# Masked softmax attention over a graph: the probabilities of two tiles of four turned by DMA instead of TensorE

## The chip, the cores and the metric

The kernel runs on one core of a Trainium2 chip. The metric is device time in microseconds. Before the change it ran in 1118.65 us (median of 3 runs, 1117.63 to 1120.09).

## The reference

```python
anchor_adj = jnp.einsum('md,de,ne->mn', x, weight, input)   # x, input: (6144, 128); weight: (128, 128)
scores = jnp.where(adj > 0, anchor_adj, -2**32 + 1)         # adj: (6144, 6144) int32, sparse, with diagonal
atten = jax.nn.softmax(scores / 0.07, axis=1)
x = _layernorm(x + atten @ input, axis=-1)                  # eps 1e-5
```

Everything is float32. The low temperature makes exact scores necessary, so the kernel carries most operands as two f16 halves, a high and a low one, and forms a product from three matmuls (high x high, high x low, low x high).

## The kernel before

The 6144 rows of x are 12 groups of 4 tiles of 128 rows. For each group the 6144 columns are taken in thirds of 2048. A group and a third make a unit; there are 36. Within a unit the masked scores of 4 tiles x 2048 columns are made, turned into probabilities, transposed, and multiplied by the values; an online softmax (peaks, `shrink`) joins the three thirds.

The order of the work is written out by hand on every engine, as loops over a turn or step t. A unit has 16 steps of 128 columns. At step t each engine does its part of several pipelines that are offset against each other:

- TensorE (PE): `turn_p(t)` (L345) transposes the step's 4 blocks of 128 x 128 f32 probabilities into one PSUM bank of a ring of three (`T`); `scores_of(t + 20)` (L368 to L370) makes 512 columns of scores of one tile in `S`, two steps to a pair; `product(s)` (L382 to L384) adds three matmuls of the step three behind to `O`. `products_at` gives steps 15 and 0 of a unit two such products and steps 1 and 2 none, since O has a single bank, which is copied out in between. `turn_back` (L352) transposes O once a unit, and `turn_x` and `product_of_x` prepare the next group.
- ScalarE (ACT): `split_high(t)` (L454) writes the transposed probabilities as f16, `pT_high`; `exponentials(n)` (L442) runs once in four steps over a tile's 2048 columns in place, reading and writing `scores`.
- VectorE (DVE): `add_mask(pair)` (L559), every second step, adds the mask to 1024 scores from PSUM, writes them to `scores` and keeps the row maximum; `split_low(t)` (L581) writes the remainder `pT_low`. Once a unit it merges O into `acc`; once a group `finish(g, k)` makes y = acc / total + x and its statistics (L624, L629, L633) at the steps k = 7 to 12 of the unit after the group.
- GpSimd (POOL): `make_mask(n)` (L252, L254) turns the int32 adj of one tile and third, 128 x 2048, into 0 or -2^100 in two instructions. It waits until DVE has used the mask of four tiles before. Once a group, `normalize(g - 1)` (L269 to L272) stands in front of mask n = 12g + 10: it waits for the statistics, then makes the rows of the output.
- SyncE (SP): issues every DMA, in order. `load_adj(n)` (L213) waits until the load three before has been clamped by POOL. `store(g - 2)` (L218) stands ahead of load 12g + 1.

In `split_high`, `split_low` and `product` the pair of f16 tiles lies in a ring of `P_RING` = 4 steps; each waits by `pv_done` for the product that used its place. All four tiles pass from exp to product through PE, PSUM, ACT and DVE:

```python
for i in range(TILES):
    last = nc.tensor.transpose(b[:, i * P:(i + 1) * P], scores[:, U % 2, i, k * P:(k + 1) * P], ident[:])
```

Of the kernel before, what the change touches and what calls it, by code (L numbers as in the profile page):

```python
# [5 lines left out]
P = 128  # L6
# [31 lines left out]
def build(nc, x, adj, inp, weight, out):  # L38
# [22 lines left out]
    P_RING, ADJ_RING, X_RING = 4, 3, 3  # L61
# [5 lines left out]
    with ctx:  # L67
# [59 lines left out]
        def o_at(t):  # L127
            return (t - 4) // STEPS - 1 if t % STEPS == 4 and 1 <= t // STEPS <= UNITS else None
# [5 lines left out]
        def q_at(t):  # L134
            g = (t + 25) // 48
            return g if (t + 25) % 48 == 0 and 1 <= g < GROUPS else None
# [46 lines left out]
        exp_done, high_ready, low_ready = sem("exp_done"), sem("high_ready"), sem("low_ready")  # L183
        pv_done, oT_ready, merged = sem("pv_done"), sem("oT_ready"), sem("merged")
# [11 lines left out]

        block = ctx.enter_context(nc.Block())

        @block.sync
        def _(sp):  # L200
            def load_x(g):
                if g >= X_RING:
                    sp.wait_ge(y_ready, TILES * (g - X_RING + 1))
                rows = x[g * TILES * P:(g + 1) * TILES * P, :].rearrange("(t p) d -> p t d", p=P)
                sp.dma_start(x_res[:, g % X_RING], rows).then_inc(xres_in[g % X_RING], 16)

            def load_adj(n):
                if n >= ADJ_RING:
                    sp.wait_ge(clamped, n - ADJ_RING + 1)
                U, i = divmod(n, TILES)  # L210
                g, h = divmod(U, THIRDS)
                rows = adj[(g * TILES + i) * P:(g * TILES + i + 1) * P, h * COLS:(h + 1) * COLS]
                sp.dma_start(adj_sb[:, n % ADJ_RING], rows).then_inc(adj_in[n % ADJ_RING], 16)  # L213

            def store(g):
                sp.wait_ge(out_ready, TILES * (g + 1))
                rows = out[g * TILES * P:(g + 1) * TILES * P, :].rearrange("(t p) d -> p t d", p=P)
                sp.dma_start(rows, o_sb[:]).then_inc(stored, 16)  # L218
# [6 lines left out]
            for n in range(N_TILES):  # L225
# [5 lines left out]
                load_adj(n)  # L231
            store(GROUPS - 2)
            for i in range(0, TILES, 2):
                sp.wait_ge(last_ready, i + 2)
                rows = out[((GROUPS - 1) * TILES + i) * P:((GROUPS - 1) * TILES + i + 2) * P, :]
                sp.dma_start(rows.rearrange("(t p) d -> p t d", p=P), o_sb[:, i:i + 2]).then_inc(stored, 16)
# [3 lines left out]
        def _(pool):  # L240
# [40 lines left out]
            for n in range(N_TILES):  # L281
# [5 lines left out]
                make_mask(n)  # L287
# [3 lines left out]
        def _(pe):  # L291
# [435 lines left out]
```

## Time and profile before

| | |
|---|---|
| median of 3 runs | 1118.65 us |
| profiled execution | 1118.63 us |
| its span | 1116.8 us |
| PE busy | 1056.5 us (95%) |
| DVE busy | 904.2 us (81%) |
| ACT busy | 673.2 us (60%) |
| POOL busy | 616.0 us (55%) |
| DMA, mean share of 16 engines | 42.5% on SP's queue, 160.51 MB |

The span runs from the first to the last instruction in the trace; the execution's own time has 1.8 us around it. A matmul's end is modelled, so that the record of a 512-column product is 0.38 us long while the next one starts 0.22 us later: what a matmul costs on PE is the distance between starts.

### The profile page before, as it was taken

To read this page: it belongs to the slowest core of one execution; us is meant where nothing else is said; L and a number is where in the kernel's file an instruction comes from. 1 tells how busy PE (TensorE), PEld (TensorE's weight loads), DVE (VectorE), ACT (ScalarE), POOL (GpSimd) and SP (SyncE) were. 2 spreads that over 40 slices of the span, in tenths; PEclk is the share of its full clock that TensorE was granted. 3 is DMA by queue.
4 is the path that set the end of the run, shared out by engine and by line. 5 is a ranking of instruction groups with operands and counts; after the bars stand their busy time and mean duration, and the time that the engine had idled before them with its cause. 6 is when DMAs were issued, how large, how long until landed. Compare 5 with 4: busy or idle time off the path is not lost.

```text
span 1116.8 us, 17641 instructions
## 1 busy us (share of the span) xinstructions
PE 1056.5 (95%) x6078; PEld 640.4 (57%) x6078; DVE 904.2 (81%) x1785; ACT 673.2 (60%) x971; POOL 616.0 (55%) x411
## 2 busy tenths in 40 slices
PE   2799999999999999999999999999999999999996
PEld 1355655555566566556556565555556655655664
DVE  7887787788788788888779778778878878887875
ACT  2666665666656666566666666566665666656663
POOL 4854547556556554654753754755655655465420
PEclk9999999999999999999999999999999999999999
DMA  9644434443443533542643643444344353354100
GB/s 305 211 145 158 151 117 160 161 151 126 158 150 122 199 128 108 200 151 79 220 140 109 207 149 117 161 161 151 127 161 148 123 199 130 106 189 152 43 6 10
DMA packets 39882, 161.64 MB, mean 145 GB/s; under 512 B 2800, under 2 KB 21360, under 8 KB 21360
## 3 DMA queue, kind: packets, MB, share of 16 engines
q1 hardware_dynamic: 39792, 160.51, 42.5%
q8 instruction: 48, 0.79, 0.3%
q14 instruction: 42, 0.34, 0.1%
HBM read 157.35 MB, written 3.15 MB: 144 GB/s over the span
## 4 chain that ended last, share of the span: by engine, by line
PE 78%; issue 9%; DVE 7%; ACT 4%; DMA 1%; SPq 0%; ACTq 0%; POOLq 0%; DVEq 0%; POOL 0%
PE T L345 18%; PE O L382 10%; PE O L384 10%; PE O L383 10%; PE S L370 9%; PE S L369 9%; PE S L368 9%; DVE pT_low L581 2%; PE T L352 2%; ACT pT_high L454 2%; DVE scores L559 1%; ACT oT L460 1%; DVE v_low L533 1%; DVE total L604 1%; PE T L329 1%
## 5 line engine op out<-in xcount | busy, mean ns | idle before, releaser
L454 ACT ACTIVATE pT_high<-T 128x512 f16<-128x512 f32 x576 | 333.3, 596 | 387.2 <-PE T L345 387.1
L581 DVE SCALAR_TENSOR_TENSOR pT_low<-T,pT_high 128x512 f16<-128x512 f32 x576 | 390.1, 688 | 190.3 <-ACT pT_high L454 180.1
L252 POOL TENSOR_SCALAR mask<-adj_sb 128x2048 bf16<-128x2048 int32 x144 | 273.8, 1901 | 313.0 <-DVE peak L559 299.4
L345 PEld LDWEIGHTS T<-ident,scores 128*128 128x128 f32 x2304 | 286.7, 141 | 117.6 <-DVE pT_low L581 5.8
L345 PE MATMUL T<-ident,scores 128*128 128x128 f32 x2304 | 346.5, 273 | 2.5 <-ACT scores L442 1.3
L442 ACT ACTIVATE scores<-scores,nbias,e_row 128x2048 f32<-128x2048 f32 x144 | 301.6, 2094 | 10.9 <-DVE nbias L569 10.9
L254 POOL TENSOR_SCALAR mask<-mask 128x2048 bf16<-128x2048 bf16 x144 | 275.3, 1911 | 12.0
L368 PE MATMUL S<-kT,qT_high 128*128 128x512 f16 x576 | 219.7, 381 | 0.0
L369 PE MATMUL S<-kT,qT_high 128*128 128x512 f16 x576 | 219.6, 381 | 0.0
L370 PE MATMUL S<-kT,qT_low 128*128 128x512 f16 x576 | 219.5, 381 | 0.0
L382 PE MATMUL O<-pT_high,v_high 128*128 128x512 f16 x576 | 218.3, 379 | 0.5 <-ACT oT L460 0.4
L384 PE MATMUL O<-pT_high,v_low 128*128 128x512 f16 x576 | 218.3, 379 | 0.0
L383 PE MATMUL O<-pT_low,v_high 128*128 128x512 f16 x576 | 218.3, 379 | 0.0
L559 DVE CUSTOM_DVE_ANT_0 scores<-S,mask,half_peak 128x1024 f32<-128x1024 f32 x144 | 183.5, 1274 | 0.9 <-PE S L370 0.6
L559 DVE CUSTOM_DVE_ANT_0 scores<-S,mask,peak 128x1024 f32<-128x1024 f32 x96 | 122.2, 1273 | 0.0
L370 PEld LDWEIGHTS S<-kT,qT_low 128*128 128x128 f16 x576 | 56.6, 98 | 68.8 <-issue 1.6
L384 PEld LDWEIGHTS O<-pT_high,v_low 128*128 128x128 f16 x576 | 56.4, 98 | 68.0
L382 PEld LDWEIGHTS O<-pT_high,v_high 128*128 128x128 f16 x576 | 56.4, 98 | 67.0 <-DVE pT_low L581 0.7
L383 PEld LDWEIGHTS O<-pT_low,v_high 128*128 128x128 f16 x576 | 56.4, 98 | 65.9
L269 POOL TENSOR_SCALAR rstd<-meanvar 128x4 f32<-128x4 f32 x11 | 2.2, 199 | 114.0 <-DVE meanvar L633 114.0
L369 PEld LDWEIGHTS S<-kT,qT_high 128*128 128x128 f16 x576 | 56.7, 98 | 12.1 <-issue 4.5
L559 DVE CUSTOM_DVE_ANT_0 scores<-S,mask 128x1024 f32<-128x1024 f32 x48 | 58.3, 1215 | 3.2 <-POOL mask L254 1.8
(75 smaller groups left out, 547.6 us busy)
## 6 DMA issues: line engine op xcount, KB each, us to landing
adj_sb<-in_adj_dram SPq DMA_DIRECT2D x144, 1024.0 KB, 4.9
x_res<-in_x_dram SPq DMA_DIRECT2D x12, 256.0 KB, 5.4
out_dram<-o_sb SPq DMA_DIRECT2D x11, 256.0 KB, 2.2
scores<-in_L_gnn_input_dram SPq DMA_DIRECT2D x3, 768.0 KB, 7.9
scores<-in_L_gnn_input_dram SPq DMA_DIRECT2D x1, 512.0 KB, 8.4
scores<-in_L_gnn_input_dram SPq DMA_DIRECT2D x1, 256.0 KB, 6.4
out_dram<-o_sb SPq DMA_DIRECT2D x2, 128.0 KB, 1.8
w_sb<-in_L_gnn_weight_dram SPq DMA_DIRECT2D x1, 64.0 KB, 1.9
```

Of the source, the lines that this page charges most:

```text
L254: nc.gpsimd.tensor_scalar(m, m, BIG, -BIG, ALU.mult, ALU.add).then_inc(mask_ready, 1)
L345: last = nc.tensor.transpose(b[:, i * P:(i + 1) * P], scores[:, U % 2, i, k * P:(k + 1) * P], ident[:])
L368: nc.tensor.matmul(b, qT[0][:, g % 2, rows], kT[:, 0, cols], start=True, stop=False)
L369: nc.tensor.matmul(b, qT[0][:, g % 2, rows], kT[:, 1, cols], start=False, stop=False)
L370: last = nc.tensor.matmul(b, qT[1][:, g % 2, rows], kT[:, 0, cols], start=False, stop=True)
L382: nc.tensor.matmul(O[:], v[0][:, n], pT[0][:, s % P_RING], start=(j == 0), stop=False)
L383: nc.tensor.matmul(O[:], v[0][:, n], pT[1][:, s % P_RING], start=False, stop=False)
L384: nc.tensor.matmul(O[:], v[1][:, n], pT[0][:, s % P_RING], start=False, stop=(j == STEPS - 1)).then_inc(pv_done, 1)
L442: nc.scalar.activation(p, p, ACT.Exp, bias=nbias[:, U % 2, i:i + 1], scale=e_row[:, U // THIRDS % 2, i:i + 1], accum_out=sums[:, U % 3, i: ...
L454: nc.scalar.activation(pT[0][:, t % P_RING], bank("p", t)[:], ACT.Copy, scale=PROB_SHIFT).then_inc(high_ready, 1)
L559: nc.vector.tensor_tensor_reduce(out=scores[:, U % 2, i, cols], in0=S[pair % 2][:], in1=mask[:, i, cols], scale=1.0, scalar=before, op0=AL ...
L581: nc.vector.scalar_tensor_tensor(out=pT[1][:, t % P_RING], in0=bank("p", t)[:], scalar=PROB_SHIFT, in1=pT[0][:, t % P_RING], op0=ALU.mult, ...
```

## The change

The probabilities of tiles 0 and 1 of a unit no longer go through PE. They are split in row layout: `split_rows_high` on ACT and `split_rows_low` on DVE write f16 high and low rows (`rows`, 128 x 2 x 512) for a chunk C of four steps, from `scores` in SBUF. SP then transposes each of the two with one DMA of 256 KB (`turn_rows(C)`) into the places of tiles 0 and 1 in `pT`. `pT` is now a ring of three chunks of four steps (`P_RING`), `rows` a ring of two (`ROW_RING`). Tiles 2 and 3 stay on PE: `turn_p` does two steps of these two tiles at once (`AT_ONCE` = 2), so four transposes every second step, and the splits of the PSUM bank handle two steps in one instruction of 128 x 512. A product waits for its chunk's two DMAs, and so do the splits that write to a place of `rows` again.

Masks and adj come in halves of 1024 columns: twice as many loads, ring of 5 halves in place of 3 wholes, and twice as many mask instructions. POOL waits for the first four parts of `v_low` before the masks of tile 1. `merge`, `turn_back`, `finish` and the next group's q move two steps later.

```diff
@@ -58,7 +58,15 @@
...
     K_EARLY = 4
-    P_RING, ADJ_RING, X_RING = 4, 3, 3
+    P_RING, ROW_RING, ADJ_RING, X_RING = 3, 2, 5, 3
+    BY_DMA = 2
+    BY_PE = TILES - BY_DMA
+    BLOCKS = CH // P
+    AT_ONCE = BLOCKS // BY_PE
+    HALF = COLS // 2
     K_EDGES = (0, 12, 24, 36, 44, 48)
@@ -75,9 +83,10 @@
...
         scores = sb("scores", [P, 2, TILES, COLS], f32)
-        adj_sb = sb("adj_sb", [P, ADJ_RING, COLS], i32)
-        mask = sb("mask", [P, TILES, COLS], bf16)
-        pT = [sb(f"pT_{h}", [P, P_RING, CH], f16) for h in ("high", "low")]
+        adj_sb = sb("adj_sb", [P, ADJ_RING, HALF], i32)
+        mask = sb("mask", [P, 2 * TILES, HALF], bf16)
+        rows = [sb(f"rows_{h}", [P, ROW_RING, BY_DMA, CH], f16) for h in ("high", "low")]
+        pT = [sb(f"pT_{h}", [P, P_RING, TILES, BLOCKS, P], f16) for h in ("high", "low")]
         oT = sb("oT", [P, TILES * P], f32)
@@ -194,6 +205,10 @@
...
+        def rows_are_turned(eng, C):
+            eng.wait_ge(dma_turned[C % P_RING], 32 * (C // P_RING + 1))
         block = ctx.enter_context(nc.Block())
@@ -201,21 +216,32 @@
...
-            def load_adj(n):
-                if n >= ADJ_RING:
-                    sp.wait_ge(clamped, n - ADJ_RING + 1)
...
+            def load_adj(m):
+                if m >= ADJ_RING:
+                    sp.wait_ge(clamped, m - ADJ_RING + 1)
+                n, part = divmod(m, 2)
                 U, i = divmod(n, TILES)
                 g, h = divmod(U, THIRDS)
-                rows = adj[(g * TILES + i) * P:(g * TILES + i + 1) * P, h * COLS:(h + 1) * COLS]
-                sp.dma_start(adj_sb[:, n % ADJ_RING], rows).then_inc(adj_in[n % ADJ_RING], 16)
+                at = h * COLS + part * HALF
+                sp.dma_start(adj_sb[:, m % ADJ_RING],
+                             adj[(g * TILES + i) * P:(g * TILES + i + 1) * P, at:at + HALF]).then_inc(adj_in[m % ADJ_RING], 16)
+            def turn_rows(C):
+                wait(sp, pv_done, BLOCKS * (C - P_RING + 1))
+                to = [pT[h][:, C % P_RING, 0:BY_DMA].rearrange("p t b q -> p (t b) q") for h in range(2)]
+                of = [rows[h][:, C % ROW_RING].rearrange("p t c -> p (t c)") for h in range(2)]
+                sp.wait_ge(row_high_ready, C + 1)
+                sp.dma_start(to[0], of[0], transpose=True).then_inc(dma_turned[C % P_RING], 16)
+                sp.wait_ge(row_low_ready, C + 1)
+                sp.dma_start(to[1], of[1], transpose=True).then_inc(dma_turned[C % P_RING], 16)
@@ -228,12 +254,17 @@
...
                     store(g - 2)
-                load_adj(n)
+                load_adj(2 * n)
+                load_adj(2 * n + 1)
+                if n >= 8:
+                    turn_rows(n - 8)
+            for C in range(N_TILES - 8, N_TILES):
+                turn_rows(C)
             store(GROUPS - 2)
...
             sp.wait_ge(stored, 16 * (GROUPS + 1))
@@ -245,13 +276,13 @@
...
-            def make_mask(n):
-                pool.wait_ge(adj_in[n % ADJ_RING], 16 * (n // ADJ_RING + 1))
-                wait(pool, s_used, 2 * (n - TILES) + 2)
-                m = mask[:, n % TILES]
-                nc.gpsimd.tensor_scalar(m, adj_sb[:, n % ADJ_RING], 1.0, 0.0, ALU.min, ALU.max).then_inc(clamped, 1)
-                pool.wait_ge(clamped, n + 1)
-                nc.gpsimd.tensor_scalar(m, m, BIG, -BIG, ALU.mult, ALU.add).then_inc(mask_ready, 1)
+            def make_mask(m):
+                pool.wait_ge(adj_in[m % ADJ_RING], 16 * (m // ADJ_RING + 1))
+                wait(pool, s_used, m - 2 * TILES + 1)
+                half_mask = mask[:, m % (2 * TILES)]
+                nc.gpsimd.tensor_scalar(half_mask, adj_sb[:, m % ADJ_RING], 1.0, 0.0, ALU.min, ALU.max).then_inc(clamped, 1)
+                pool.wait_ge(clamped, m + 1)
+                nc.gpsimd.tensor_scalar(half_mask, half_mask, BIG, -BIG, ALU.mult, ALU.add).then_inc(mask_ready, 1)
@@ -284,7 +315,10 @@
...
                     normalize(g - 1)
-                make_mask(n)
+                if n == 1:
+                    pool.wait_ge(v_low, K_EARLY)
+                make_mask(2 * n)
+                make_mask(2 * n + 1)
             root_variance(GROUPS - 1)
@@ -336,13 +370,16 @@
...
-            def turn_p(t):
-                U, k = divmod(t, STEPS)
-                b = take_bank("p", t)
+            def turn_p(turn):
+                U, k = divmod(turn * AT_ONCE, STEPS)
+                b = take_bank("p", turn)
                 if k == 0:
                     pe.wait_ge(exp_done, TILES * (U + 1))
-                for i in range(TILES):
-                    last = nc.tensor.transpose(b[:, i * P:(i + 1) * P], scores[:, U % 2, i, k * P:(k + 1) * P], ident[:])
+                for i in range(BY_PE):
+                    for j in range(AT_ONCE):
+                        at = (i * AT_ONCE + j) * P
+                        last = nc.tensor.transpose(b[:, at:at + P], scores[:, U % 2, BY_DMA + i, (k + j) * P:(k + j + 1) * P],
+                                                   ident[:])
                 last.then_inc(turned, 1)
@@ -373,15 +410,19 @@
...
                 U, j = divmod(s, STEPS)
-                pe.wait_ge(low_ready, s + 1)
+                C, b = divmod(s, BLOCKS)
+                pe.wait_ge(low_ready, s // AT_ONCE + 1)
+                if b == 0:
+                    rows_are_turned(pe, C)
                 if j == 0:
...
                 n = U % THIRDS * STEPS + j
-                nc.tensor.matmul(O[:], v[0][:, n], pT[0][:, s % P_RING], start=(j == 0), stop=False)
-                nc.tensor.matmul(O[:], v[0][:, n], pT[1][:, s % P_RING], start=False, stop=False)
-                nc.tensor.matmul(O[:], v[1][:, n], pT[0][:, s % P_RING], start=False, stop=(j == STEPS - 1)).then_inc(pv_done, 1)
+                high, low = (pT[h][:, C % P_RING, :, b] for h in range(2))
+                nc.tensor.matmul(O[:], v[0][:, n], high, start=(j == 0), stop=False)
+                nc.tensor.matmul(O[:], v[0][:, n], low, start=False, stop=False)
+                nc.tensor.matmul(O[:], v[1][:, n], high, start=False, stop=(j == STEPS - 1)).then_inc(pv_done, 1)
@@ -448,10 +489,21 @@
...
-            def split_high(t):
-                act.wait_ge(turned, turn_of["p", t] + 1)
-                wait(act, pv_done, t - P_RING + 1)
-                nc.scalar.activation(pT[0][:, t % P_RING], bank("p", t)[:], ACT.Copy, scale=PROB_SHIFT).then_inc(high_ready, 1)
+            def split_high(turn):
+                C, b = divmod(turn * AT_ONCE, BLOCKS)
+                act.wait_ge(turned, turn_of["p", turn] + 1)
+                wait(act, pv_done, AT_ONCE * (turn + 1) - P_RING * BLOCKS)
+                nc.scalar.activation(pT[0][:, C % P_RING, BY_DMA:TILES, b:b + AT_ONCE].rearrange("p t b q -> p t (b q)"),
+                                     bank("p", turn)[:, 0:BY_PE * AT_ONCE * P].rearrange("p (t c) -> p t c", t=BY_PE),
+                                     ACT.Copy, scale=PROB_SHIFT).then_inc(high_ready, 1)
+            def split_rows_high(C):
+                U, j = divmod(C, CHUNKS)
+                act.wait_ge(exp_done, TILES * U + BY_DMA)
+                if C >= ROW_RING:
+                    rows_are_turned(act, C - ROW_RING)
+                nc.scalar.activation(rows[0][:, C % ROW_RING], scores[:, U % 2, 0:BY_DMA, j * CH:(j + 1) * CH],
+                                     ACT.Copy, scale=PROB_SHIFT).then_inc(row_high_ready, 1)
@@ -486,6 +538,9 @@
...
                         shrinks(n // TILES)
+                C, late = divmod(t + 9, 4)
+                if late == 0 and 0 <= C < N_TILES:
+                    split_rows_high(C)
@@ -575,11 +630,24 @@
...
-            def split_low(t):
-                dve.wait_ge(high_ready, t + 1)
-                wait(dve, pv_done, t - P_RING + 1)
-                nc.vector.scalar_tensor_tensor(out=pT[1][:, t % P_RING], in0=bank("p", t)[:], scalar=PROB_SHIFT,
-                                               in1=pT[0][:, t % P_RING], op0=ALU.mult, op1=ALU.subtract).then_inc(low_ready, 1)
+            def split_low(turn):
+                C, b = divmod(turn * AT_ONCE, BLOCKS)
+                dve.wait_ge(high_ready, turn + 1)
+                wait(dve, pv_done, AT_ONCE * (turn + 1) - P_RING * BLOCKS)
+                high, low = (pT[h][:, C % P_RING, BY_DMA:TILES, b:b + AT_ONCE].rearrange("p t b q -> p t (b q)")
+                             for h in range(2))
+                nc.vector.scalar_tensor_tensor(
+                    out=low, in0=bank("p", turn)[:, 0:BY_PE * AT_ONCE * P].rearrange("p (t c) -> p t c", t=BY_PE),
+                    scalar=PROB_SHIFT, in1=high, op0=ALU.mult, op1=ALU.subtract).then_inc(low_ready, 1)
+            def split_rows_low(C):
+                U, j = divmod(C, CHUNKS)
+                dve.wait_ge(row_high_ready, C + 1)
+                if C >= ROW_RING:
+                    rows_are_turned(dve, C - ROW_RING)
+                nc.vector.scalar_tensor_tensor(
+                    out=rows[1][:, C % ROW_RING], in0=scores[:, U % 2, 0:BY_DMA, j * CH:(j + 1) * CH], scalar=PROB_SHIFT,
+                    in1=rows[0][:, C % ROW_RING], op0=ALU.mult, op1=ALU.subtract).then_inc(row_low_ready, 1)
@@ -615,20 +683,20 @@
...
             def finish(g, k):
-                if k == 7:
+                if k == 9:
                     steps.reach(marks["rtotal"])
...
                     dve.wait_ge(merged, THIRDS * (g + 1))
-                if 7 <= k < 7 + TILES:
-                    i = k - 7
+                if 9 <= k < 9 + TILES:
+                    i = k - 9
...
-                if 8 <= k < 8 + TILES:
-                    i = k - 8
+                if 10 <= k < 10 + TILES:
+                    i = k - 10
...
-                if 9 <= k < 9 + TILES:
-                    i = k - 9
+                if 11 <= k < 11 + TILES:
+                    i = k - 11
@@ -675,8 +743,11 @@
...
                     v_low_part(late_k_at(t + 2))
-                if 0 <= t < TURNS:
-                    split_low(t)
+                if 0 <= t < TURNS and t % AT_ONCE == 0:
+                    split_low(t // AT_ONCE)
+                C, late = divmod(t + 7, 4)
+                if late == 0 and 0 <= C < N_TILES:
+                    split_rows_low(C)
                 if scored and pair % 2 == 1:
@@ -694,7 +765,7 @@
...
                             reciprocal_sums(U // THIRDS)
-                    if k == 5:
+                    if k == 7:
                         merge(U)
...
```

The remaining places of the diff adapt the turns to `AT_ONCE` (T's ring, the loops over t), move o_at to step 6, q_at by two steps and LAST by two, add the semaphores, rename a variable in `load_x` and `store`, and let `add_mask` wait for its own half mask.

On SP, the queue of DMAs; before, in the middle of the program (adj_sb is a load of adj, out_dram a store):

```order
L213 DMA adj_sb<-in_adj_dram 128x2048 [waits clamped] x7
L218 DMA out_dram<-o_sb 128x4x128 [waits out_ready]
L213 DMA adj_sb<-in_adj_dram 128x2048 [waits clamped] x5
L205 DMA x_res<-in_x_dram 128x4x128 [waits y_ready]
L213 DMA adj_sb<-in_adj_dram 128x2048 [waits clamped] x7
```

and after, around a store:

```order
L229 DMA adj_sb<-in_adj_dram 128x1024 [waits clamped] x2
L237 DMA_TRANSPOSE pT_high<-rows_high 128x8x128 [waits row_high_ready,pv_done]
L239 DMA_TRANSPOSE pT_low<-rows_low 128x8x128 [waits row_low_ready]
L244 DMA out_dram<-o_sb 128x4x128 [waits out_ready]
L229 DMA adj_sb<-in_adj_dram 128x1024 [waits clamped] x2
L237 DMA_TRANSPOSE pT_high<-rows_high 128x8x128 [waits row_high_ready,pv_done]
```

Between two pairs of loads of adj there are now two transposing DMAs, and they stand behind the loads' wait for `clamped`, which POOL signals, and behind the store's wait for `out_ready`.

On DVE, the same stretch of a unit (ISA is `add_mask`, S to scores); before:

```order
L581 SCALAR_TENSOR_TENSOR pT_low<-T,pT_high 128x512 [waits pv_done,high_ready]
L569 TENSOR_SCALAR nbias<-peak,ne_row 128x1 [waits exp_done,s_used]
L581 SCALAR_TENSOR_TENSOR pT_low<-T,pT_high 128x512 [waits pv_done,high_ready]
L559 ISA scores,half_peak<-S,mask 128x1024 [waits mask_ready,s_ready]
L559 ISA half_peak 128x1
L581 SCALAR_TENSOR_TENSOR pT_low<-T,pT_high 128x512 [waits pv_done,high_ready] x2
L559 ISA scores,peak<-S,mask,half_peak 128x1024 [waits s_used,s_ready]
```

and after:

```order
L639 SCALAR_TENSOR_TENSOR pT_low<-T,pT_high 128x2x256 [waits pv_done,high_ready]
L624 TENSOR_SCALAR nbias<-peak,ne_row 128x1 [waits exp_done,s_used]
L648 SCALAR_TENSOR_TENSOR rows_low<-scores,rows_high 128x1024 [waits dma_turned1,row_high_ready]
L614 ISA scores,half_peak<-S,mask 128x1024 [waits mask_ready,s_ready]
L614 ISA half_peak 128x1
L639 SCALAR_TENSOR_TENSOR pT_low<-T,pT_high 128x2x256 [waits pv_done,high_ready]
L614 ISA scores,peak<-S,mask,half_peak 128x1024 [waits s_used,mask_ready,s_ready]
```

Of four pT_low of a chunk two are left, each over two steps of two tiles, and one rows_low of 1024 columns has come ahead of the next mask.

On ACT, around a copy of O; before:

```order
L460 COPY oT<-O 128x512 [waits turned,pv_done]
L442 ACTIVATE scores,sums<-scores,nbias,e_row 128x2048 [waits total_ready,e_ready,bias_ready]
L454 ACTIVATE pT_high<-T 128x512 [waits pv_done,turned] x4
L442 ACTIVATE scores,sums<-scores,nbias,e_row 128x2048 [waits bias_ready]
```

and after:

```order
L512 COPY oT<-O 128x512 [waits turned,pv_done]
L483 ACTIVATE scores,sums<-scores,nbias,e_row 128x2048 [waits total_ready,e_ready,bias_ready]
L496 ACTIVATE pT_high<-T 128x2x256 [waits pv_done,turned]
L505 ACTIVATE rows_high<-scores 128x1024 [waits dma_turned0,exp_done]
L496 ACTIVATE pT_high<-T 128x2x256 [waits pv_done,turned]
L483 ACTIVATE scores,sums<-scores,nbias,e_row 128x2048 [waits bias_ready]
```

A rows_high, which waits for the turn of the chunk two before it (`dma_turned`), stands between pT_high of PSUM banks; everything behind it on ACT waits too.

## Rows read from the trace of the kernel before

**Rows 1.** The page, part 1: busy us, share, instructions of each engine.

```profile
PE 1056.5 (95%) x6078; PEld 640.4 (57%) x6078; DVE 904.2 (81%) x1785; ACT 673.2 (60%) x971; POOL 616.0 (55%) x411
```

**Rows 2.** Windows: PE, PEld, DVE, ACT, POOL busy, then clock, DMA share, GB/s.

```profile
200.00:496.00 296.00, 290.06 (x1671) 176.09 (x1669) 242.18 (x483) 182.17 (x265) 170.87 (x111) 1.00 0.44 149
```

**Rows 3.** Timeline of PE, two stretches: start us, length, line, tiles.

```profile
411.88 0.60 PE L345 MATMUL T<-ident,scores 128*128 128x128 f32 x4
...
414.26 0.60 PE L345 MATMUL T<-ident,scores 128*128 128x128 f32 x4
...
415.35 0.60 PE L345 MATMUL T<-ident,scores 128*128 128x128 f32 x4
...
434.97 0.60 PE L345 MATMUL T<-ident,scores 128*128 128x128 f32 x4
435.40 0.38 PE L368 MATMUL S<-kT,qT_high 128*128 128x512 f16 x1
```

**Rows 4.** Chain of waits: start us, length, the turn back of two units.

```profile
655.58 0.66 PE T L352 x4
...
743.98 0.66 PE T L352 x4
```

**Rows 5.** The page, part 5: the costly groups that the change touches.

```profile
L454 ACT ACTIVATE pT_high<-T 128x512 f16<-128x512 f32 x576 | 333.3, 596 | 387.2 <-PE T L345 387.1
L581 DVE SCALAR_TENSOR_TENSOR pT_low<-T,pT_high 128x512 f16<-128x512 f32 x576 | 390.1, 688 | 190.3 <-ACT pT_high L454 180.1
L252 POOL TENSOR_SCALAR mask<-adj_sb 128x2048 bf16<-128x2048 int32 x144 | 273.8, 1901 | 313.0 <-DVE peak L559 299.4
...
L442 ACT ACTIVATE scores<-scores,nbias,e_row 128x2048 f32<-128x2048 f32 x144 | 301.6, 2094 | 10.9 <-DVE nbias L569 10.9
```

**Rows 6.** The line of v_low, then timelines of DVE and POOL.

```profile
L533 DVE SCALAR_TENSOR_TENSOR v_low<-scores,k_scale,v_high x12: 745/1262/2372, 20.2 to 70.4; 128x512 f16<-128x512 f32 x12
...
20.24 4.47 DVE L533 SCALAR_TENSOR_TENSOR v_low<-scores,k_scale,v_high 128x512 f16<-128x512 f32 x2 [0.86 <-ACT v_high L416]
...
45.01 1.04 DVE L533 SCALAR_TENSOR_TENSOR v_low<-scores,k_scale,v_high 128x512 f16<-128x512 f32 x1
...
45.59 2.22 POOL L254 TENSOR_SCALAR mask<-mask 128x2048 bf16<-128x2048 bf16 x1
```

**Rows 7.** Timelines of DVE and POOL where a group is normalized.

```profile
435.97 0.17 DVE L633 BATCH_NORM_AGGREGATE meanvar<-bn 128x2 f32<-128x6 f32 x1
...
436.23 0.20 POOL L269 TENSOR_SCALAR rstd<-meanvar 128x4 f32<-128x4 f32 x1 [10.39 <-DVE meanvar L633]
...
440.78 1.89 POOL L252 TENSOR_SCALAR mask<-adj_sb 128x2048 bf16<-128x2048 int32 x1
```

**Rows 8.** Waits of SP's queue: us in total, times, longest; then its timeline.

```profile
SPq L213 <- POOL mask L252: 797.5, 141, 8.6
SPq L218 <- POOL o_sb L272: 191.6, 11, 25.8
...
442.70 0.33 SPq L213 DMA_DIRECT2D adj_sb<-in_adj_dram  x1
```

**Rows 9.** The page, parts 3 and 6: queue and DMA issues, us to landing.

```profile
q1 hardware_dynamic: 39792, 160.51, 42.5%
...
adj_sb<-in_adj_dram SPq DMA_DIRECT2D x144, 1024.0 KB, 4.9
x_res<-in_x_dram SPq DMA_DIRECT2D x12, 256.0 KB, 5.4
out_dram<-o_sb SPq DMA_DIRECT2D x11, 256.0 KB, 2.2
```

More of the change, by code:

```diff
@@ L127, in o_at @@
         def o_at(t):
-            return (t - 4) // STEPS - 1 if t % STEPS == 4 and 1 <= t // STEPS <= UNITS else None
+            return (t - 6) // STEPS - 1 if t % STEPS == 6 and 1 <= t // STEPS <= UNITS else None
         def x_at(t):
@@ L134, in q_at @@
         def q_at(t):
-            g = (t + 25) // 48
-            return g if (t + 25) % 48 == 0 and 1 <= g < GROUPS else None
+            g = (t + 23) // 48
+            return g if (t + 23) % 48 == 0 and 1 <= g < GROUPS else None
         def rows_at(t):
@@ L183, in build @@
         exp_done, high_ready, low_ready = sem("exp_done"), sem("high_ready"), sem("low_ready")
+        row_high_ready, row_low_ready = sem("row_high_ready"), sem("row_low_ready")
+        dma_turned = [sem(f"dma_turned{j}") for j in range(P_RING)]
         pv_done, oT_ready, merged = sem("pv_done"), sem("oT_ready"), sem("merged")
@@ L203, in load_x @@
                     sp.wait_ge(y_ready, TILES * (g - X_RING + 1))
[L204 to L209 removed]
+                of = x[g * TILES * P:(g + 1) * TILES * P, :].rearrange("(t p) d -> p t d", p=P)
+                sp.dma_start(x_res[:, g % X_RING], of).then_inc(xres_in[g % X_RING], 16)
+            def load_adj(m):
+                if m >= ADJ_RING:
+                    sp.wait_ge(clamped, m - ADJ_RING + 1)
+                n, part = divmod(m, 2)
                 U, i = divmod(n, TILES)
                 g, h = divmod(U, THIRDS)
[L212 to L213 removed]
+                at = h * COLS + part * HALF
[9 more added lines that the diff above has]
+                sp.dma_start(to[1], of[1], transpose=True).then_inc(dma_turned[C % P_RING], 16)
             def store(g):
                 sp.wait_ge(out_ready, TILES * (g + 1))
[L217 to L218 removed]
+                to = out[g * TILES * P:(g + 1) * TILES * P, :].rearrange("(t p) d -> p t d", p=P)
+                sp.dma_start(to, o_sb[:]).then_inc(stored, 16)
             sp.dma_start(w_sb[:], weight).then_inc(w_in, 16)
@@ L234, in _ @@
                 sp.wait_ge(last_ready, i + 2)
-                rows = out[((GROUPS - 1) * TILES + i) * P:((GROUPS - 1) * TILES + i + 2) * P, :]
-                sp.dma_start(rows.rearrange("(t p) d -> p t d", p=P), o_sb[:, i:i + 2]).then_inc(stored, 16)
+                to = out[((GROUPS - 1) * TILES + i) * P:((GROUPS - 1) * TILES + i + 2) * P, :]
+                sp.dma_start(to.rearrange("(t p) d -> p t d", p=P), o_sb[:, i:i + 2]).then_inc(stored, 16)
             sp.wait_ge(stored, 16 * (GROUPS + 1))
@@ L471, in _ @@
             for t in range(FIRST, LAST):
-                if 0 <= t < TURNS:
-                    split_high(t)
+                if 0 <= t < TURNS and t % AT_ONCE == 0:
+                    split_high(t // AT_ONCE)
                 if t % STEPS == 1 and 1 <= t // STEPS <= UNITS:
@@ L550, in add_mask @@
                 dve.wait_ge(s_ready, pair + 1)
+                dve.wait_ge(mask_ready, pair + 1)
                 if part == 0:
-                    dve.wait_ge(mask_ready, n + 1)
                     before = peak[:, h - 1, i:i + 1] if h else -3e38
@@ L558, in add_mask @@
                 cols = slice(part * 2 * CH, (part + 1) * 2 * CH)
-                nc.vector.tensor_tensor_reduce(out=scores[:, U % 2, i, cols], in0=S[pair % 2][:], in1=mask[:, i, cols],
+                nc.vector.tensor_tensor_reduce(out=scores[:, U % 2, i, cols], in0=S[pair % 2][:], in1=mask[:, pair % (2 * TILES)],
                                                scale=1.0, scalar=before, op0=ALU.add, op1=ALU.max,
@@ L677, in _ @@
                     v_low_part(late_k_at(t + 2))
-                if 0 <= t < TURNS:
-                    split_low(t)
+                if 0 <= t < TURNS and t % AT_ONCE == 0:
+                    split_low(t // AT_ONCE)
+                C, late = divmod(t + 7, 4)
+                if late == 0 and 0 <= C < N_TILES:
+                    split_rows_low(C)
                 if scored and pair % 2 == 1:
```

6 lines of the change are left out of this document (3 added, 3 removed).

## The prediction, made before the changed kernel ran

> **What bounds the kernel now.** I read the page's engine totals first: TensorE (PE) is busy 95% of the span, VectorE (DVE) 81%, ScalarE (ACT) and GpSimd (POOL) 55 to 60% [rows 1]. A steady stretch says the same without the lead-in: of 296 us PE is busy 290.06, DVE 242.18, at a granted clock of 1.00, so the faster level, 2.4 GHz [rows 2]. Then I took the length of things on PE from the timeline. A step (four transposes, three products for S, three for O) lasts 1.74 us, of which the four transposes take 0.43; the steps k = 15 and k = 0 of a unit carry six products for O and last 2.38; k = 1 and 2 carry none and last 1.09 [rows 3]. Three units take 743.98 - 655.58 = 88.4 us, so a unit takes 29.5 [rows 4]. Its PE content is 16 x 1.73 = 27.7, plus 0.44 for the turn back and about 0.3 for x and q: 28.4. About 1 us of a unit is waiting, and 1116.8 - 36 x 29.47 = 56 us lie ahead of and behind the units. So the order on PE sets the end, and DVE is next: 242.18 / 10.04 units = 24.1 us of each 29.5.
>
> **The change, part by part.**
>
> PE: half the transposes go, 8 groups of four in place of 16 in a unit. Each takes 0.43 us and stands between products with nothing beside it, so 8 x 0.43 = 3.5 us a unit, 125 us over 36 units, if nothing else becomes late. PE content is then 24.9 us a unit.
>
> DVE: 8 of 16 pT_low go, 0.677 us each (390.1 / 576) [rows 5]: 5.4 us less. Four rows_low of 1024 columns come, with both sources in SBUF. The nearest row is v_low, the same instruction with both sources in SBUF and 512 columns: 0.745 us at its shortest [rows 6]. 512 more columns cost by pT_low's own rate at most another 0.69, by the width alone about 0.53, so 1.28 each and 5.1 us a unit. But v_low's median is 1.262 and its longest 2.372. In the row that starts at 45.01 it takes 1.04 while a mask on POOL ends, and POOL's next mask, begun at 45.59, takes 2.22 in place of 1.90 [rows 6]: either engine holds the other up. With POOL at work some 65% of the time (616.0 / 36 = 17.1 us a unit [rows 1], of 26.3) and masks cut to half their length (1.901 us for 2048 columns [rows 5], about 1.0 for 1024), a rows_low meets one two times in three and waits 0.5 us: 0.3 each, 1.2 a unit. DVE stands at 24.1 - 5.4 + 5.1 + 1.2 = 25.0 us a unit, level with PE's 24.9.
> By the Trainium skill, page SBUF — State Buffer, section "SBUF: two separate sides", a DVE instruction with two SBUF inputs and a GpSimd one that reads SBUF exclude each other for a whole instruction; the trace agrees. Had the rule meant that each rows_low loses a full mask, this would be the third rival below.
>
> ACT: 8 pT_high of 0.58 us go, four rows_high of about half an exponential of 2048 columns (2.094 / 2 = 1.05 [rows 5]) come: nothing gained or lost at 60%. POOL: as many columns in twice as many instructions, at most 0.1 us each more. Both hide behind PE.
>
> Two engines at 25 us with waits on each other don't run at 25.0: today PE alone needs 28.4 and takes 29.5. I take 26.3 a unit; ends are 25.5 (half today's wait) and 27.5. 36 x 26.3 + 56 = 1003 us.
>
> Lead-in: POOL now waits for the first v_low before its second mask. The first two v_low took 4.47 us together [rows 6] where 1.5 would do; PE's first K transposes wait for them. Over the first four this gives back about 5 us; the masks that start later are needed only every two steps. 1003 - 5 = 998.
>
> DMA and SP: each chunk of four steps now has 2 x 512 KB of adj and 2 transposing DMAs of 256 KB. No row shows a transposing DMA. The queue's 160.51 MB took 42.5% of 1116.8 us [rows 9], 2.96 us per MB, so 3.1 us of a chunk's 6.6 are adj; at that rate one transpose costs 0.78 us, the low end. The high end is the landing of x_res, 256 KB in short rows: 5.4 us each [rows 9]. The store of 256 KB, landed in 2.2 us with its fixed part, is nearest. I take 0.8 of transfer and 1.4 of fixed time (2.2 - 0.78): 4.7 us of a chunk's 6.6 busy, hidden.
> The Trainium skill, page DMA: Bandwidth & Descriptors, section "Why a DMA increments its semaphore by 16 and not by 1", has a table by which an earlier generation issued a transpose one tile at a time, 262,144 cycles for 8,192 of them; for 64 tiles of 16 x 128 and a sequencer of 1.2 GHz that is an estimate of 1.7 us of SP per transpose, which no row here shows. By it the path below is some 2 us longer and the whole would be 1115.
>
> The new wait. SP works in order, and turn_rows(C) stands behind load_adj(2C+16) and load_adj(2C+17), which wait until POOL has clamped half tile 2C+12. Mostly that is early: pair 2C+4 frees the mask at t = 4C-10, while P_RING allows the turn at 4C-5 and its readers come at 4C-1 (ACT's rows_high of C+2) and 4C+3 (PE). Once in a group it isn't. POOL normalizes the last group ahead of half tile 24g+20, and that is the one for which C = 12g+4 waits. Today this costs nothing: POOL idles for meanvar, SP's queue stands 191.6 us in the 11 stores behind it, and only loads with slack are behind [rows 8]. Now transposes are. In before the statistics were ready at 436.14, 2.9 us after PE began k = 12 (one step of 1.74 ahead of 434.97), and POOL's next mask began at 440.78 [rows 3, 7]. `finish` moves from k = 12 to k = 14, so they come when PE is near the end of k = 15. From there:
> - POOL normalizes 4.64 us [rows 7], clamps a half tile 0.98: 5.6.
> - SP issues the load (0.33 [rows 8]) and two transposes; 512 KB of adj ahead 1.55, 2 x 0.78, fixed 1.4, issues 0.66: 5.5 to landing.
> - ACT, which stands at rows_high(12g+6), needs 1.05, pT_high 0.5; DVE pT_low 0.7: 2.3 before the product of step 48g+16.
> That is 13.4 us. PE has in front of that product the end of k = 15, k = 0 (2.38 - 0.43 + 0.2), k = 1 and 2 (0.87 each) and three products for S (0.65): about 4.5. It stands for 8.9 us, and some 0.6 more since DVE has then a rows_low ahead of its mask: 9.5. Groups g = 1 to 10 have it (the last one has no loads left): 95 us. DVE, the other full engine, stands with it (its pT_low waits for ACT), so nothing is caught up.
>
> Sum: 1003 - 5 + 95 = 1093 us for the profiled execution's 1116.8 span; that ran 1118.63 in all, within 0.02 us of the median 1118.65, so the predicted time is 1095.
>
> **Rivals.**
> 1. The full gain: the group's stall doesn't come because the statistics or the transposes arrive sooner. For it: there are 8 steps between the turn and its product. Against: the queue order above. Time 998 + 2 = 1000, to 1040 if DVE's waits are worse.
> 2. The transfers set the pace. Two transposes and two loads take more than a unit's quarter, 7.4 us today: that starts at (7.4 - 3.1) / 2 = 2.1 us per transpose with its issue. The place is SP's queue, the cost comes on all 144 chunks. At the store's 2.2 us, serial: 144 x 7.5 + 56 = 1136; at 2.5: 1222; at x_res's 5.4: 2058. For it: no row shows such a DMA, the nearest (2.2) is past the point. Against: most of the 2.2 is fixed time, which overlaps.
> 3. The shared memory port: each rows_low takes as v_low did at the start, 2.23 for 512 columns, 1.5 over its shortest. Then DVE has 23.8 + 4 x 1.5 = 29.8 us a unit, and 36 x 30 + 51 = 1131. For it: half of the twelve v_low took over 1.262 us. Against: half masks halve the wait. It decides from a wait of 1.2 each, where DVE's 28.6 and a us of waiting make today's 29.5.
>
> **How the numbers follow.** Forecast 45%; its own range, from 25.5 to 27.5 us a unit and a stall of 7 to 12, is 1055 to 1140, and some 70% of it is faster than before. Full gain 17%. Transfers 25%, nearly all slower. Port 13%, a third of it faster. Faster: 0.32 + 0.17 + 0.05 = 0.54; within 0.2%, about what a measurement can tell from no change, 0.05; slower 0.41. The range 1005 to 1225 leaves out half of the full gain (8%) and the transfers beyond 2.5 us (some 10%).
>
> **What would show it.** A unit without a group's end near 26.3 us, DVE busy over 90% there; rows_low near 1.3 to 1.6 us. Once in a group PE should stand about 9 us with ACT at rows_high waiting for a DMA, just after POOL's o_sb. If the page names the DMA as releaser in every unit, it is rival 2; if rows_low has a mean over 2.2, rival 3; if PE stands nowhere over 3 us, rival 1. I am wrong in the sum if a transpose lands in 2 us or less behind its loads, or takes over 5.

## The result, and the profile after

| | median us | runs | span of the profiled run |
|---|---|---|---|
| before | 1118.19 (1117.58 to 1120.49) | 15 | 1116.8 |
| after | 1121.12 (1118.32 to 1122.87) | 15 | 1119.8 |

The ratio of after to before is 1.0019, with a 95% interval of 1.0011 to 1.0028: 0.2% slower, not the 2% faster that was forecast. The profiled execution of after took 1121.57 us.

The page of after: its totals (before in [rows 1]), PE's busy tenths in 40 slices, PE's granted clock and the chain's shares:

```profile
PE 955.6 (85%) x4926; PEld 508.2 (45%) x4926; DVE 915.5 (82%) x1641; ACT 650.3 (58%) x827; POOL 763.8 (68%) x699
...
PE   3689995996996997899699699699799969969996
...
PEclk9989998998997999899899899899989989989998
...
q1 hardware_dynamic: 364656, 236.05, 86.9%
...
PE 33%; DVE 25%; issue 15%; DMA 12%; POOL 8%; ACT 3%; SPq 2%; DVEq 0%; ACTq 0%; POOLq 0%
```

PE's busy time fell by 101 us (1056.5 to 955.6) and the span grew by 3. The dips in PE's row come at even distances, one per group of rows, and the clock row dips with them. DMA, which was 1% of the chain, is 12%. The waits name the place (columns: us in total, times, longest us; ACT, DVE, POOL and PE, then SP's queue):

```profile
ACT rows_high L505 <- DMA pT_low<-rows_low: 185.4, 47, 13.2
...
DVE pT_low L639 <- ACT pT_high L496: 173.9, 71, 12.4
POOL rstd L300 <- DVE meanvar L701: 157.8, 11, 14.4
...
PE O L423 <- DVE pT_low L639: 100.3, 12, 10.1
...
SPq L229 <- POOL mask L283: 234.3, 71, 18.3
```

The last row answers to [rows 8]: the loads wait for POOL far less in all than before (797.5 us), but now transposes stand behind them. PE stands for 100 us in 12 pieces, of which ten are about 10 us. One of them step by step, from the chain of waits (start us, length):

```profile
528.78 0.18 DVE meanvar L701
...
529.04 0.21 POOL rstd L300
...
531.27 2.34 POOL o_sb L303 x3
533.61 1.02 POOL mask L283
534.62 0.02 issue
534.64 0.33 SPq L229
...
535.07 1.24 SPq L237
...
536.36 4.49 DMA pT_low<-rows_low
...
540.93 0.04 ACT rows_high L505
```

And what the engines do meanwhile, from the timelines of SP, ACT, DVE and PE:

```profile
517.31 17.66 SPq L229 DMA_DIRECT2D adj_sb<-in_adj_dram  x2
...
535.07 1.24 SPq L237 DMA_TRANSPOSE pT_high<-rows_high  x1
536.36 2.46 SPq L239 DMA_TRANSPOSE pT_low<-rows_low  x1
...
540.93 1.06 ACT L505 ACTIVATE rows_high<-scores 128x1024 f16<-128x1024 f32 x1 [13.18 <-DMA pT_low<-rows_low]
...
542.50 0.69 DVE L639 SCALAR_TENSOR_TENSOR pT_low<-T,pT_high 128x512 f16<-128x512 f32 x1 [12.37 <-ACT pT_high L496]
...
532.87 0.38 PE L407 MATMUL S<-kT,qT_low 128*128 128x512 f16 x1
543.25 0.61 PE L423 MATMUL O<-pT_high,v_high 128*128 128x512 f16 x1 [10.00 <-DVE pT_low L639]
545.94 0.61 PE L405 MATMUL S<-kT,qT_high 128*128 128x512 f16 x1 [0.37 <-DVE half_peak L614]
```

SP comes to its pair of loads at 517.31, and issues the second of them only at 534.64: it is held by POOL, which waits for the statistics and then normalizes. The transposes behind the loads need nothing from either. When PE comes back, its matmuls start 0.43 us apart in place of 0.22. The windows of that stretch (PE, PEld, DVE, ACT, POOL busy, granted clock, DMA share, GB/s) show why (a packet's whole time is counted in the window in which it starts, so a DMA share can pass 1):

```profile
531.00:536.00 5.00, 2.25 (x13) 1.08 (x11) 0.00 (x0) 0.00 (x0) 4.83 (x7) 1.00 0.09 11
536.00:543.20 7.20, 0.00 (x0) 0.00 (x0) 0.70 (x2) 2.27 (x4) 6.71 (x7) 0.55 1.08 259
543.20:545.00 1.80, 1.75 (x6) 1.01 (x7) 1.80 (x3) 1.80 (x2) 1.72 (x2) 0.50 1.05 318
545.00:547.00 2.00, 1.63 (x6) 0.59 (x5) 1.83 (x5) 1.01 (x3) 1.84 (x3) 0.50 1.25 273
547.00:549.00 2.00, 2.00 (x10) 0.93 (x9) 1.01 (x2) 0.39 (x1) 1.87 (x2) 1.00 0.96 299
```

The clock fell to the lower of its levels (0.50, so 1.2 GHz) while PE stood, and stayed there until about 547. So it went at all ten stops: PE worked at the lower level for another 3.3 to 6.1 us after its return, 4.5 on average. DMA stood nearly still in the first window (share 0.09), with both kinds of transfer held in the same queue.

The distance between the turns back of two units (L389, the rows that answer to [rows 4]) is 25.5 to 27.4 us for 2 of 3 units, 26.0 on average (25.96, with the shorter last ones), and 38.2 to 39.6 for the third, ten times in all, 38.7 on average. The third costs 12.8 us more. With 36 units, as in the prediction, 26 x 25.96 + 10 x 38.73 = 1062, and 57 to 58 us lie outside.

### The profile page after: what moved, and what is told of

It reads as the page before. It is cut to its first block, busy times and chain, and to the rows that moved or that the text cites. A ratio compares the mean times of both kernels' runs of the same rounds, so it can differ in the third digit from the quotient of the medians.

```text
span 1119.8 us, 15865 instructions
## 1 busy us (share of the span) xinstructions
PE 955.6 (85%) x4926; PEld 508.2 (45%) x4926; DVE 915.5 (82%) x1641; ACT 650.3 (58%) x827; POOL 763.8 (68%) x699
## 2 busy tenths in 40 slices
DMA packets 364740, 237.06 MB, mean 212 GB/s; under 512 B 309232, under 2 KB 327792, under 8 KB 364656
## 3 DMA queue, kind: packets, MB, share of 16 engines
q1 hardware_dynamic: 364656, 236.05, 86.9%
## 4 chain that ended last, share of the span: by engine, by line
PE 33%; DVE 25%; issue 15%; DMA 12%; POOL 8%; ACT 3%; SPq 2%; DVEq 0%; ACTq 0%; POOLq 0%
DMA pT_low<-rows_low 12%; DVE scores L614 10%; DVE rows_low L648 5%; PE O L423 5%; PE O L425 5%; PE O L424 5%; PE S L405 4%; PE S L406 4%; PE S L407 4%; PE T L381 4%; POOL o_sb L303 3%; POOL mask L283 2%; SPq L237 2%; ACT pT_high L496 2%; DVE pT_low L639 2%
## 5 line engine op out<-in xcount | busy, mean ns | idle before, releaser
L285 POOL TENSOR_SCALAR mask<-mask 128x1024 bf16<-128x1024 bf16 x288 | 389.6, 1353 | 23.9
L283 POOL TENSOR_SCALAR mask<-adj_sb 128x1024 bf16<-128x1024 int32 x288 | 306.0, 1063 | 128.2 <-DVE half_peak L614 58.4
L639 DVE SCALAR_TENSOR_TENSOR pT_low<-T,pT_high 128x512 f16<-128x512 f32 x288 | 198.1, 688 | 180.9 <-ACT pT_high L496 173.9
L423 PE MATMUL O<-pT_high,v_high 128*128 128x512 f16 x576 | 222.2, 386 | 100.7 <-DVE pT_low L639 100.3
L505 ACT ACTIVATE rows_high<-scores 128x1024 f16<-128x1024 f32 x144 | 151.2, 1050 | 185.8 <-DMA pT_low<-rows_low 185.4
L405 PE MATMUL S<-kT,qT_high 128*128 128x512 f16 x576 | 223.1, 387 | 22.0 <-DVE half_peak L614 21.2
L648 DVE SCALAR_TENSOR_TENSOR rows_low<-scores,rows_high 128x1024 f16<-128x1024 f32 x144 | 225.8, 1568 | 0.0
L406 PE MATMUL S<-kT,qT_high 128*128 128x512 f16 x576 | 221.8, 385 | 0.0
L496 ACT ACTIVATE pT_high<-T 128x512 f16<-128x512 f32 x288 | 167.3, 581 | 23.6 <-PE T L381 23.4
L381 PE MATMUL T<-ident,scores 128*128 128x128 f32 x1152 | 177.9, 278 | 2.3 <-ACT scores L483 2.3
L381 PEld LDWEIGHTS T<-ident,scores 128*128 128x128 f32 x1152 | 148.0, 144 | 61.7 <-issue 8.6
```

The costliest lines, as they stand in the source:

```text
L283: nc.gpsimd.tensor_scalar(half_mask, adj_sb[:, m % ADJ_RING], 1.0, 0.0, ALU.min, ALU.max).then_inc(clamped, 1)
L285: nc.gpsimd.tensor_scalar(half_mask, half_mask, BIG, -BIG, ALU.mult, ALU.add).then_inc(mask_ready, 1)
L381: last = nc.tensor.transpose(b[:, at:at + P], scores[:, U % 2, BY_DMA + i, (k + j) * P:(k + j + 1) * P], ident[:])
L405: nc.tensor.matmul(b, qT[0][:, g % 2, rows], kT[:, 0, cols], start=True, stop=False)
L406: nc.tensor.matmul(b, qT[0][:, g % 2, rows], kT[:, 1, cols], start=False, stop=False)
L423: nc.tensor.matmul(O[:], v[0][:, n], high, start=(j == 0), stop=False)
```

## The experiments

Each ran 3 rounds against the kernel before on the same chip; the ratio has its 95% interval. Theory 1 is that of the prediction: the stall of a group is SP's order. Theories 2 and 3 are set out in the first expectation, theory 4 in that of run 6.

**1. Turns two tiles ahead in SP's queue.**

```diff
             for n in range(N_TILES):
                 g, r = divmod(n, THIRDS * TILES)
+                if n >= 6:
+                    turn_rows(n - 6)
...
                 load_adj(2 * n + 1)
-                if n >= 8:
-                    turn_rows(n - 8)
-            for C in range(N_TILES - 8, N_TILES):
+            for C in range(N_TILES - 6, N_TILES):
```

> The changed kernel with one thing moved: on SP, the two transposes of a chunk stand two tiles of adj earlier in the queue (turn_rows(n - 6) ahead of load_adj(2n) in place of turn_rows(n - 8) behind it), so that they no longer wait for the masks behind a group's normalization. Theory 1 (a group's stall: SP's loads wait for POOL's clamp behind normalize, and the transposes stand behind the loads): no stop of PE over 3 us in a group, no fall of the clock, every unit 25.5 to 26 us; 36 x 25.9 + 56 = 988 us, so 980 to 1000. Theory 2 (the DMA engines are the pace; the stall only gathers what they owe, since their packets took 27 us a unit in all): the stall goes, but each unit gets longer, 27 us or more; 1028 to 1080. Theory 3 (P_RING and the landing of 5 us set the pace, not the place in the queue): 1110 to 1125.

Measured: 994.73 us, ratio 0.8898 (0.8880 to 0.8915), against the kernel before; the two lines take 126 us off the changed kernel. Its page:

```profile
PE 929.3 (94%) x4926; PEld 502.2 (51%) x4926; DVE 912.3 (92%) x1641; ACT 647.4 (65%) x827; POOL 753.5 (76%) x699
...
PE   3699999999999999999998999999999999999996
...
PEclk9999999999999999999999999999999999999998
...
q1 hardware_dynamic: 364656, 236.05, 96.5%
...
L505 ACT ACTIVATE rows_high<-scores 128x1024 f16<-128x1024 f32 x144 | 150.9, 1048 | 0.3 <-DMA pT_low<-rows_low 0.2
```

No dips; ACT's wait for the DMA went from 185.4 us to 0.2. Units are 24.9 to 28.8 us long, 26.2 on average, and the first turn back comes at 87.2 us in place of 94.8. That makes up the 126: ten stalls of 12.8 less and 7.6 at the start, against 0.2 more in each unit. Theory 1 holds. Theory 3 is out. Theory 2 asked for units of 27 us or more and is out in that form: the queue's share is 96.5%, but ACT waits for a transpose only once. What is left of waits for the DMA is POOL's for adj, 91.2 us in 57 times; run 9 takes that up. This is also the version that beats both kernels.

**2. POOL normalizes two tiles later, SP as it was.**

```diff
-                if r == 10 and g >= 1:
-                    normalize(g - 1)
+                if r == 0 and g >= 2:
+                    normalize(g - 2)
...
-                if r == 1 and g >= 2:
+                if r == 3 and g >= 2:
                     store(g - 2)
```

(The last but one group is normalized after the loop.)

> The changed kernel with SP's order of loads and transposes as it is, but POOL normalizes a group two tiles of masks later, and the store stands two tiles later too. Theory 1: the masks that the loads wait for are clamped ahead of the normalization, so the stall goes as in the other run, 985 to 1015 us. If the wait of the transposes has another cause than normalize in POOL's order, the stall stays: 1110 to 1125. Theory 2 as in the other run: 1028 to 1080.

Measured: 1031.35 us, ratio 0.9224 (0.9210 to 0.9238). The stall of 13 us is gone without a change to SP's order of loads and turns, so it was normalize in front of the masks that held them. It misses theory 1's range by 16 us: one unit in three is still 29.1 us long, and ACT waits for a DMA 91.5 us in 61 small pieces. Turns behind loads are late at other places too, by a few us at most. Which wait of SP's it is each time I didn't separate.

**3 and 4. The statistics one step sooner, one step later.** In `finish`, the steps k at which y, its statistics and their mean and variance begin, 9, 10 and 11, become 8, 9 and 10. In the later version all three begin at k = 12 for the same tile: the last of them, which POOL waits for, is one step later, and y and its statistics are three and two.

> The changed kernel with finish (y and its statistics) one step sooner, k = 8 to 13 in place of 9 to 14, all else as it is. Theory 1: the statistics come one step (1.5 to 2 us) sooner, and each of 10 or 11 stalls is shorter by that: 15 to 22 us less, 1099 to 1107 us. Theories 2 and 3: no change, 1119 to 1123.

> The changed kernel with finish one step later, k = 10 to 15. Theory 1: 15 to 25 us more, 1136 to 1147 us. Theories 2 and 3: no change, 1119 to 1123.

Measured: 1098.88 us (ratio 0.9826, 0.9812 to 0.9841) and 1136.17 us (1.0167, 1.0150 to 1.0184), so 22 less and 15 more than 1121.12. The long units are 36.5 to 37.3 us and 40.2 to 40.9 us, against 38.2 to 39.6. On average a long unit is 1.7 us shorter and 1.9 longer, ten times: the stall follows the time of the statistics. That is 17 of the 22 us; of the 19 in the later run the other units, a little shorter there, give some back.

**5. Turns only swapped with the loads beside them.** As run 1 with `turn_rows(n - 8)` ahead of `load_adj(2 * n)`.

> The changed kernel with the transposes of a chunk only swapped with the pair of loads beside them on SP: turn_rows(n - 8) ahead of load_adj(2n), a dose between the changed kernel and the one with turn_rows(n - 6). Theory 1: now the chunk 12g + 5 is the one that waits for the mask behind the normalization, and its product is needed 4 steps (about 6 us) later. PE's stop of 10 us becomes about 4, too short for the clock to fall: 10 stalls shorter by 6 to 9 us, 1030 to 1060 us. If the stall were due to the number of loads in the DMA rings ahead of a transpose, the swap would remove it wholly: 990 to 1000.

Measured: 1066.29 us, ratio 0.9538 (0.9505 to 0.9571), 6 over the range. The long units are 32.8 to 34.0 us, 33.1 on average beside 26.1, so 7.1 us are left of 12.8, where the chunk that waits is needed four steps later. That is the dose that theory 1 asks for in direction and near in size.

One half of the expectation failed. PE's stop did become 4.1 us, but the clock was not spared. Windows of one stop and of what follows it (columns as above):

```profile
513.90:516.90 3.00, 0.00 (x0) 0.00 (x0) 0.00 (x0) 1.32 (x2) 2.79 (x3) 1.00 1.15 274
...
518.00:523.70 5.70, 5.22 (x14) 2.48 (x15) 5.13 (x7) 4.05 (x5) 5.38 (x5) 0.50 1.09 244
```

At all ten stops of 4.1 us the clock fell to 0.50, and PE worked at that level for 5.8 us on average after its return. Half of that, 2.9 us, is about what the long unit has over the stop itself (7.1 - 4.3 = 2.8, the stop taken from one matmul's real end to the next one's start). Ten times 2.8 is more than the 6 us by which the range was missed.

**6. One transpose a chunk left out, on top of run 1.** From the fourth chunk on the low halves of tiles 0 and 1 are old ones; whoever waits for a chunk counts one transpose less.

```diff
-                sp.wait_ge(row_low_ready, C + 1)
-                sp.dma_start(to[1], of[1], transpose=True).then_inc(dma_turned[C % P_RING], 16)
+                if C < P_RING:
+                    sp.wait_ge(row_low_ready, C + 1)
+                    sp.dma_start(to[1], of[1], transpose=True).then_inc(dma_turned[C % P_RING], 16)
```

> The kernel with turn_rows(n - 6), and of its two transposes a chunk the one of rows_low left out from the fourth chunk on (the product reads older values there). In that kernel the DMA engines are busy 100% by their packets' time. Theory 2, in what is left of it (now the DMAs pace it): 256 KB of transposes less a chunk, 960 to 980 us. Theory 4 (PE at 94% and DVE at 92% pace it, and the DMA share of 1.0 is packets that wait in queues): 990 to 998, no change.

Measured: 1004.19 us, ratio 0.8980 (0.8963 to 0.8998), which is 9.5 us slower than run 1. The queue's share fell from 96.5% to 71.1% and nothing was won, which speaks against the DMA engines as the pace of run 1. Why it is slower neither theory says. VectorE's y went from a mean of 580 to 713 ns, while rows_low fell from 1458 to 1410: masks fall on other instructions of DVE. That is what the trace shows beside it, and not a proof.

**7. The second mask instruction over whole tiles, on top of run 1.**

```diff
-                nc.gpsimd.tensor_scalar(half_mask, half_mask, BIG, -BIG, ALU.mult, ALU.add).then_inc(mask_ready, 1)
+                if m % 2:
+                    at = m % (2 * TILES) - 1
+                    both = mask[:, at:at + 2].rearrange("p m c -> p (m c)")
+                    nc.gpsimd.tensor_scalar(both, both, BIG, -BIG, ALU.mult, ALU.add).then_inc(mask_ready, 2)
```

(`pool.wait_ge(clamped, m + 1)` stands under the same condition.)

> The kernel with turn_rows(n - 6), and the second mask instruction on POOL over a whole tile of 2048 columns in place of two halves. If DVE's rows_low waits for the mask that runs on POOL, rows_low grows from a mean of about 1.5 us to 1.8 or more, and since DVE is nearly full the whole gets longer: 1000 to 1040 us. If the two don't exclude each other, or DVE isn't near the bound: 990 to 998.

Measured: 1018.85 us, ratio 0.9108 (0.9093 to 0.9123), 24 us over run 1. From the grouped instructions of this kernel:

```profile
L652 DVE SCALAR_TENSOR_TENSOR rows_low<-scores,rows_high 128x1024 f16<-128x1024 f32 x144 | 232.7, 1616 | 0.0
```

In run 1 the mean was 1458. DVE got 30 us busier (942.8 against 912.3) with the same instructions. It grew less than the 1.8 us expected, but the direction and the cost are those of an instruction of DVE with two SBUF inputs that waits for the mask on POOL. A rival is not separated from it: a first half mask is now ready only with the second, and POOL's wait for adj grew too, from 91.2 to 174.0 us. DVE waits for no mask in either trace, so the longer instructions are the nearer reading.

**8. The halves alone, on the kernel before.** Masks, adj and the wait for v_low as in the change, nothing else.

> The kernel before the change, with only the second part of it: masks and adj in halves, ring of 5 halves, and POOL waiting for the first four v_low before the masks of tile 1; no transposing DMA. The lead-in gets about 5 us shorter (v_low no longer waits for masks) and the small DVE instructions that meet a mask wait half as long, 0.4 us a unit or less on PE's path: 1100 to 1116 us. If halves cost POOL or SP something that shows: over 1120.

Measured: 1111.86 us, ratio 0.9935 (0.9920 to 0.9950). A group takes 88.1 us in place of 88.4 [rows 4], some 3 us over twelve, and the first turn back in the trace comes 3.6 us sooner. So this part of the change gains 7 us by itself.

**9. Turns one tile ahead beside the swap.** `turn_rows(n - 7)` ahead of the loads.

> As the first run, but the transposes only one tile of adj earlier than there beside the swap: turn_rows(n - 7) ahead of load_adj(2n). Theory 1: the chunk that waits behind the normalization is 12g + 6, whose product is needed at step 48g + 27, after the mask is clamped, so the stall is gone here too; and the loads of adj are issued 4 steps sooner than with n - 6, so POOL waits less than 91 us for them. 988 to 1000 us if POOL's waits were hidden, 980 to 990 if not.

Measured: 1005.17 us, ratio 0.8988 (0.8974 to 0.9001), so 10 us over run 1 where I had hoped for less. POOL waits less for adj as expected (41.2 us in place of 91.2), and ACT waits again for the DMA: 80.3 us, 61 times, 3.4 at the most. So POOL's wait for adj was hidden in run 1; that ACT's is not hidden here is my reading of the 10 us.

**10. Run 1 with the statistics one step sooner.**

> turn_rows(n - 6) and finish one step sooner, the two edits that were each faster by themselves. Theory 1: once no transpose stands behind the normalization, the time of the statistics no longer matters: 991 to 998 us, as turn_rows(n - 6) alone. If their time still counts: 975 to 985.

Measured: 996.65 us, ratio 0.8909 (0.8894 to 0.8924), within 2 us of run 1. The step that was worth 22 us in the changed kernel is worth nothing once no transpose stands behind the normalization. With runs 3 and 4 this ties their effect to the stall.

## Why the prediction was wrong

Its mechanism was right and a term of its sum was too small. Predicted were 1095 us, measured 1121: 26 more, which is more than the gain that was forecast. The step that failed is the price of a group's stall, "It stands for 8.9 us, and some 0.6 more": 9.5 us in the prediction, 12.8 in the trace. Point by point:

- The new wait: right in place (the load for half tile 24g + 20), in count (ten) and in its cause (runs 1 to 5, 10). By its terms: normalization 4.65 us (forecast 4.64), clamp and issue 1.03 (0.98), release to landing 6.2 (5.5), landing to the product 2.4 (2.3). From the statistics to PE's product 14.3 us, forecast 13.4. PE had 4.1 us of work in it, not 4.5, and stood 10.2, not 8.9.
- The term that was furthest off is what comes behind the stop, "some 0.6 more". The ten long units are 12.8 us longer on average and the ten stops 10.1, so 2.7 come after the stop. PE started again at the lower clock and kept it for 4.5 us on average, of which half is lost, and in the stop shown S waited 0.37 us for DVE. The prediction had the granted clock of 1.00 in its rows, and asked nowhere what a stop of 9 us does to it. Stall 12.8 in place of 9.5: 33 us over ten groups.
- PE's gain: right. Half the transposes go at the same 0.43 us. PE's busy time fell by 101 us where 125 were forecast, but in run 1, where the clock stays up, by 127. A unit without the stall is 25.96 us (forecast 26.3), or 26.2 in run 1. That term was 36 x 0.34 = 12 us too long, and this luck hid a third of what the stall lacked.
- DVE: rows_low at 1.58 us (1.28 and 0.3 of waiting) was 1.568 in the trace, at 1191 to 2086 ns. Level with PE it was: 92% beside 94% in run 1.
- Masks in halves: 1.04 us alone; forecast 1.0. The mean of the second kind is 1353 ns, which fits a rows_low that holds POOL up in turn.
- Lead-in: 5 us forecast. The first turn back comes at 94.8 us in place of 95.4, so 0.6 were gained. Run 8 gains 3.6 by the same halves without a transposing DMA, and run 1 gains 8.2 (87.2). From 20 to 95 us ACT waits 9.1 us for transposes in the changed kernel and in run 1 not at all: at the start too they stand behind loads in the queue.
- Outside the units are 57.5 us in place of 51, and 4.4 of these 6.5 are the lead-in; what the other 2 are stays open. Together 32.7 - 12.2 + 6.5 = 27.0: the span is 1119.8 us in place of 1093.
- Rival 1's 1000 us was what the order of the queue held back: run 1 gives 994.7.
- Rival 2: a transpose landed in 5.0 to 5.6 us (medians) behind its loads and in 3.6 to 3.8 in run 1, and its issue took 1.24 us alone and up to 4.4. That is past the point of 2.1 and at the prediction's own sign of being wrong, "or takes over 5", but the latency overlaps: units of 26.2 us in run 1, and no gain with half of the transposes in run 6.
- Rival 3 was right as a mechanism and small in size.

The prediction's estimate of the issue, 1.7 us per transpose from the Trainium skill's table for an earlier generation (DMA: Bandwidth & Descriptors, section "Why a DMA increments its semaphore by 16 and not by 1"), stands beside a shortest issue of 1.23 us here. The issue of pT_low, right behind another transpose, has a median of 2.83 us in the changed kernel and of 1.33 in run 1; what makes it longer no run separates.

## What to carry to other kernels

A queue that runs in order passes on the waits of everything ahead. Before work with a deadline is put into a queue, list what each entry ahead of it waits for, once per period of the slowest loop and not only in the steady step; a wait that cost nothing (191.6 us of SP's standing before) costs all once something needed is behind it. Here the order of two lines was worth 126 us, eleven per cent. And a stop of PE is dearer than its length: count the restart at the lower clock, here some 2.7 us each time, after stops of 10 us and of 4 alike.

## What the runs showed of the hardware

- At each of the ten stops of PE of 10 us the granted clock fell to 0.50 within the stop, and came back 3.3 to 6.1 us after its end. At each of the ten stops of 4.1 us in run 5 it fell too, and came back 3.3 to 7.9 us after the end. In the means of the profiled runs: 0.945 with stops of 10 us, 0.963 with 4 (run 5), 0.995 without (run 1).
- A transposing DMA of 128 x 1024 f16, SBUF to SBUF: 1.23 us at the least to issue, 3.0 to 9.0 us to landing in the changed kernel, with loads beside it. The queue's 144 x 2 of them brought 236.05 MB in all (160.51 before [rows 9]) and 364,656 packets in place of 39,792.
- A high DMA share by packet time does not show a bound by itself: 96.5% in run 1, 71.1% in run 6, and the run with less was slower.
